# Self attention in one pipeline of 64 units instead of two halves of 32

**Profiler page.** The page is one execution under the profiler, slowest core; times in us unless marked ns, Lnnn a source line. Parts: engine busy times, 40 slices in busy tenths (PEclk is TensorE's granted clock), DMA queues, the critical chain, the costliest instruction groups (busy, mean ns, idle before and its releaser), DMA issues. The chain is left out here.

```text
span 1601.8 us, 19509 instructions
## 1 busy us (share of the span) xinstructions
PE 1223.7 (76%) x6812; PEld 787.6 (49%) x6812; DVE 985.8 (62%) x2407; ACT 624.8 (39%) x1048; POOL 440.7 (28%) x342
## 2 busy tenths in 40 slices
PE   4786996993799973799975795588588977776984
PEld 3343775772444442444434553354466665564433
DVE  2763897898677747677745564555455553566644
ACT  1464443442256542256542353245222221331660
POOL 1222554562035442034442133204210000003112
PEclk8698997996699997689997577767879885776995
DMA  5211002001934100924100720280010000001100
GB/s 170 52 41 61 19 1 79 1 1 48 281 68 91 40 1 1 303 65 112 48 1 14 230 60 1 59 224 20 3 43 16 1 1 1 12 12 39 34 20 26
DMA packets 56655, 92.03 MB, mean 57 GB/s; under 512 B 14255, under 2 KB 19711, under 8 KB 56047
## 3 DMA queue, kind: packets, MB, share of 16 engines
q1 hardware_dynamic: 56559, 90.80, 20.9%
HBM read 56.03 MB, written 27.49 MB: 52 GB/s over the span
## 5 line engine op out<-in xcount | busy, mean ns | idle before, releaser
L286 POOL TENSOR_TENSOR rstd<-var_eps,consts 128x4 f32<-128x4 f32 (+1 forms) x50 | 49.8, 1003 | 470.1 <-DVE var_eps L268 470.1
L311 PE MATMUL banks<-consts,x_norm 128*128 128x128 f32 x144 | 36.0, 405 | 150.9 <-DVE x_norm L293 147.3
L311 PEld LDWEIGHTS banks<-consts,x_norm 128*128 128x128 f32 x144 | 23.7, 202 | 166.1 <-DVE x_norm L293 158.8
L929 DVE TENSOR_REDUCE s1b_score_max<-banks 128x1 f32<-128x512 f32 x128 | 82.6, 685 | 29.2 <-PE banks L914 28.9
L929 DVE TENSOR_REDUCE s1a_score_max<-banks 128x1 f32<-128x512 f32 x128 | 82.6, 686 | 29.0 <-PE banks L914 28.8
L991 ACT ACTIVATE s1a_weights<-banks 128x512 f32<-128x512 f32 x128 | 70.1, 594 | 49.7 <-PE banks L981 49.1
L991 ACT ACTIVATE s1b_weights<-banks 128x512 f32<-128x512 f32 x128 | 70.1, 594 | 49.6 <-PE banks L981 49.1
L1007 POOL TENSOR_TENSOR s1a_masked<-s1a_weights,consts 128x512 f32<-128x512 f32 x32 | 41.0, 1280 | 118.8 <-ACT s1a_weights L991 118.8
L1007 POOL TENSOR_TENSOR s1b_masked<-s1b_weights,consts 128x512 f32<-128x512 f32 x32 | 41.0, 1280 | 118.4 <-ACT s1b_weights L991 118.4
L317 ACT ACTIVATE normT_hi<-banks 128x512 fp32r<-128x512 f32 x36 | 21.1, 594 | 121.4 <-PE banks L311 121.4
L914 PE MATMUL banks<-s1b_k_stack,s1b_q_stack 96*128 96x512 f32 x128 | 58.2, 470 | 5.0 <-DVE s1b_score_max L929 3.0
(11 more groups left out here) (591 smaller groups left out, 3566.9 us busy)
## 6 DMA issues: line engine op xcount, KB each, us to landing
qk_scratch<-s1a_weights SPq DMA_DIRECT2D x32, 256.0 KB, 3.5
qk_scratch<-s1b_weights SPq DMA_DIRECT2D x32, 256.0 KB, 3.2
s1a_q_stack<-qk_scratch SPq DMA_DIRECT2D x24, 256.0 KB, 4.5
s1a_k_stack<-qk_scratch SPq DMA_DIRECT2D x24, 256.0 KB, 6.7
s1b_q_stack<-qk_scratch SPq DMA_DIRECT2D x24, 256.0 KB, 4.5
s1b_k_stack<-qk_scratch SPq DMA_DIRECT2D x24, 256.0 KB, 6.4
w1a_q_stack<-qk_scratch SPq DMA_DIRECT2D x24, 256.0 KB, 4.4
w1b_q_stack<-qk_scratch SPq DMA_DIRECT2D x24, 256.0 KB, 4.5
```

What stands on the lines that cost most here:

```text
L286: g.tensor_tensor(c.rstd[0:p, a], c.ve[0:p, a], c.K("half", 0, self.each, p), ALU.pow).then_inc(self.s_rstd, 1)
L311: mm = pe.transpose(bank[:, t * P:(t + 1) * P], self.core.n[:, NT * u + t, :], self.core.K("ident"))
L929: ins = v.tensor_reduce(self.t.mx[:, n % 2, t, lane:lane + 1], bank, AX, ALU.max)
```

**Timings so far.**

- median of 3 runs: 1605.67 us (1603.92 to 1606.46)
- profiled execution: 1603.41 us
- its span: 1601.8 us
- mean granted TensorE clock: 0.811 of full speed
- busy TensorE: 1223.7 us, 76% of the span
- busy VectorE: 985.8 us, 62%
- busy ScalarE: 624.8 us, 39%
- busy GpSimd: 440.7 us, 28%

**Computes.**

```python
# H, D, C1 = 16, 32, 128; x: (4, 512, 128)
def _mha(x, y, wq, wk, wv, ..., causal):
    xn, yn = _ln(x, lnx_g, lnx_b), _ln(y, lny_g, lny_b)
    q = jnp.einsum('bsc,hcd->bhsd', xn, wq)
    k = jnp.einsum('btc,hcd->bhtd', yn, wk)
    v = jnp.einsum('btc,hcd->bhtd', yn, wv)
    a = jax.nn.softmax(jnp.einsum('bhsd,bhtd->bhst', q, k) * D ** (-0.5), axis=-1)
    if causal:
        a = a * (jnp.arange(t)[None, :] <= jnp.arange(s)[:, None])   # masked after the softmax
    o = jnp.einsum('bhst,bhtd->bhsd', a, v).transpose(0, 2, 1, 3).reshape(..., H * D)
    x_out = x + o @ li1_w + li1_b
    h = jax.nn.gelu(_ln(x_out, ln3_g, ln3_b) @ li2_w + li2_b, approximate=False)
    return x_out + h @ li3_w + li3_b
x = _ln(xx, ln1_g, ln1_b)
x = x + _mha(x, x, a1_..., causal=True)
x = _ln(x, ln2_g, ln2_b)          # the cross attention of layer 1 follows
```

**Modification.** The two blocks become one of 64 units over all four samples, with one barrier less. Before the first unit only the first sample is normed and only steps 0, 1 and 2 are projected, written and read. Everything else is placed between units of a neighbouring sample (`side`, `mid`): the norms, the transposes, the projections of queries, keys and values of the next sample, and the output product, the feed-forward network and the last norm of the sample before. Steps from the fourth on are projected one at a time, each written to DRAM and read back just behind. The norm of the input and the gain that follows are fused (`gains`), and two chained norms become one with another epsilon. Score blocks of a later step begin one unit earlier than before. The transposed maxima use the ring of the exponentials instead of a bank of their own, and that bank (`R`) carries the side work. A GELU and a return to the table of exponentials stand between units once a sample. The core of the diff:

```diff
--- before.py
+++ after.py
@@ -212,8 +212,8 @@
         self.D = Ring([one(2), one(3)], self.sem("D_full"), self.sem("D_free"))
         narrow = self.kind == "narrow"
         self.O = Ring([one(4), one(7 if narrow else 6)], self.sem("O_full"), self.sem("O_free"))
-        if narrow:
-            self.R = Ring([one(6)], self.sem("R_full"), self.sem("R_free"))
+        if narrow or self.kind == "self":
+            self.R = Ring([one(6 if narrow else 7)], self.sem("R_full"), self.sem("R_free"))
         if self.kind:
             self.S = Ring([one(5)], self.sem("S_full"), self.sem("S_free"))
         if self.kind == "attention":
...
+class Moments:
...
+    def gains(self, v, ch, u, dst, src, name):
+
+        v.wait_ge(self.s_rstd, u + 1)
+        for i in range(NT):
+            ins = v.scalar_tensor_tensor(dst[:, i, :], src[:, i, :], self.mean(i), self.core.R(name + "g"),
+                                         ALU.subtract, ALU.mult)
+        ch.link(ins)
+        for i in range(NT):
+            ins = v.scalar_tensor_tensor(dst[:, i, :], dst[:, i, :], self.scale(i), self.core.R(name + "b"),
+                                         ALU.mult, ALU.add)
+        return ins
...
+def block_self(core):
+
+
+    STEPS, UNITS, PER = 4 * PAIR, 16 * PAIR, 16
+    core.half(None)
+    scale = DH ** -0.5
...
+        xn, xt = core.toks(core.n, 0), core.toks(core.n, 1)
+        nh, nl, th, tl = core.nh4[:, 0, :], core.nl4[:, 0, :], core.nh4[:, 1, :], core.nl4[:, 1, :]
...
+        def place(i):
+
+            return i + sum(PER * u + 8 < i for u in range(1, PAIR))
+
+        def place_hidden(u):
+            return place(PER * (u + 1) + 8) + 1 if u < PAIR - 1 else UNITS + PAIR - 1
+
...
+        def stage(n, kind, part):
+            if n < 3:
+                return p[:, n, 2 * kind + part, :].bitcast(F32R)
+            return (core.nl4 if part else core.nh4)[:, 2 + kind, :]
+
+        def landed(eng, n):
+            for sem in s_q, s_k:
+                eng.wait_ge(sem[n % 3], 48 * (n // 3 + 1))
+
+        def written(eng, n, kinds=(0, 1)):
+            for kind in kinds:
+                eng.wait_ge(s_out[kind][n % 2], 32 * (n // 2 + 1))
+
+        value_units = (6, 7, 10, 13)
+
+        def proj_ring(n):
+            return Q if n < 3 else b.R
+
+        Q = Ring([core.psum[:, 4, :], core.psum[:, 6, :]], b.sem("Q_full"), b.sem("Q_free"))
+
+        def turn_ring(u):
+            return b.R if u else Q
+
+        def pieces(i):
+
+            n, kt = divmod(i, 4)
+            n, first = (n + 1, 8 + 4 * kt) if kt < 2 else (n + 2, 4 * kt - 8)
+            return [(n, k // 4, k % 4) for k in range(first, first + 4)] if n < STEPS else []
+
...
+            def side(u, k):
+                if u + 1 < PAIR:
+                    if k == 2:
+                        turn(u + 1)
+                    if k in value_units:
+                        project_values(u + 1, value_units.index(k))
+                if k % 4 < 2 and (k < 4 or u + 1 < PAIR):
+                    project(4 * u + 3 + k // 4, k % 2)
+                if u:
+                    if k == 3:
+                        out(u - 1)
+                    if k == 6:
+                        turn_out(u - 1)
+                    if k == 8:
+                        widen(u - 1)
+                    if k == 10:
+                        narrow(u - 1)
+
+            turn(0)
+            for n in range(2):
+                for kind in range(2):
+                    project(n, kind)
+            for kt in range(NT):
+                project_values(0, kt)
+            for kind in range(2):
+                project(2, kind)
+            for piece in everything(0):
+                scores(piece)
+            turn_max(0)
+            for piece in everything(1)[:8]:
+                scores(piece)
+            Q.done(pe, item(2, 1))
+            for i in range(UNITS):
+                todo = pieces(i)
+                after_gelus = i > PER and i % PER == 9
+                if after_gelus:
+                    for piece in todo:
+                        scores(piece)
+                    sums(i - 1)
+                    values(i - 1)
+                    todo = []
+                for lane in range(4):
+                    exps(i, lane)
+                    if todo:
+                        scores(todo[lane])
+                    if lane == 1 and i % 4 == 2 and i // 4 + 1 < STEPS:
+                        turn_max(i // 4 + 1)
+                    if lane == 1 and i and not after_gelus:
+                        sums(i - 1)
+                    if lane == 3 and i and not after_gelus:
+                        values(i - 1)
+                side(*divmod(i, PER))
+            sums(UNITS - 1)
+            values(UNITS - 1)
+            out(PAIR - 1)
+            turn_out(PAIR - 1)
+            widen(PAIR - 1)
+            narrow(PAIR - 1)
 
...
+            def mid(u, k):
+
+                if k % 4 in (1, 2) and (k < 4 or u + 1 < PAIR):
+                    project(4 * u + 3 + k // 4, k % 4 - 1)
+                if k == 3 and u + 1 < PAIR:
+                    lo(u + 1)
                 if u:
+                    if k == 7:
+                        out_lo(u - 1)
+                    if k == 11:
+                        narrow(u - 1)
+
+            def side(u, k):
+                if u and k == 4:
+                    tail.apply(v, u - 1, xt, x_out(u - 1)).then_inc(s_tn, 1)
+                if u + 1 < PAIR:
+                    if k == 0:
+                        inner_stats(u + 1)
+                    if k == 1:
+                        norm.apply(v, u + 1, xn, x1(u + 1)).then_inc(s_n, 1)
+                    if k in value_units:
+                        project_values(u + 1, value_units.index(k))
+                if u + 2 < PAIR:
+                    if k == 14:
+                        outer.vector(v, u + 2, x(u + 2))
+                    if k == 15:
+                        inner(u + 2)
+                if u:
+                    if k == 3:
+                        out(u - 1)
+                        out_stats(u - 1)
+                    if k == 11:
+                        last_stats(u - 1)
+                    if k == 12:
+                        last.gains(v, ch, u - 1, x1(u - 1), x1(u - 1), "ln2")
+
...
+            for i in range(UNITS):
+                n, kt = divmod(i, 4)
+                todo = pieces(i)
+                for piece in todo[:2]:
+                    largest(piece)
+                mid(*divmod(i, PER))
+                for piece in todo[2:]:
+                    largest(piece)
+                if kt == 1 and n + 1 < STEPS:
+                    negate(n + 1)
+                if kt == 2 and n + 1 < STEPS:
+                    max_rows(n + 1)
+                if kt == 2 and n:
+                    divide(n - 1)
+                side(*divmod(i, PER))
...
+            def write(n):
+                u, m = divmod(n, 4)
+                for kind in range(2):
+                    proj_ring(n).done(sp, item(n, kind))
+                    for part in range(2):
+                        sp.dma_start(core.qkd[u, kind, m, part], f32(stage(n, kind, part)))\
+                            .then_inc(s_out[kind][n % 2], 16)
+
+            def read(n):
+                u, m = divmod(n, 4)
+                written(sp, n)
+                if n >= 3:
+                    b.A.read(sp, ("st", 4 * (n - 3) + 3, 3))
+                for kind in range(2):
+                    stack, sem = ((qs, s_q), (ks, s_k))[kind]
+                    for g, part in enumerate((0, 1, 0) if kind else (0, 0, 1)):
+                        sp.dma_start(f32(stack[32 * g:32 * g + 32, n % 3, :, :]),
+                                     core.qkd[u, kind, m, part].rearrange("(q d) n -> d q n", q=4)).then_inc(sem[n % 3], 16)
+
+            write(0)
+            write(1)
+            read(0)
+            write(2)
+            read(1)
+            read(2)
+            for n in range(3, STEPS):
+                write(n)
+                read(n)
 
 ```

More of the change, by code:

```diff
@@ L1851, in block_experts0, with __init__, mean, scale @@
         block_experts0_half(core, h)
[L1854 to L1864, removed]
-        sb = core.sb(mem, b.name + "_")
[L1866 to L1875, removed]
-        s_ones = b.sem("ones")
+class Moments:
+    def __init__(self, b, name, slot, twice=False):
+        self.core, self.twice = b.core, twice
+        self.at = slice(NT * slot, NT * slot + NT)
+        self.s_st = b.sem(name + "_st")
+        self.s_mv = b.sem(name + "_mv")
+        self.s_var = b.sem(name + "_var")
+        self.s_rstd = b.sem(name + "_rstd")
+    def mean(self, i):
+        t = self.at.start + i
+        return self.core.mv[:, t, 0:1]
+    def scale(self, i):
+        t = self.at.start + i
+        return self.core.rstd[:, t:t + 1]
+    def vector(self, v, u, src):
+        c, at = self.core, self.at.start
+        for i in range(NT):
+            ins = v.bn_stats(c.st[:, at + i, :], src[:, i, :])
+        ins.then_inc(self.s_st, 1)
```

(270 more changed lines are left out.)

157 lines of the change are left out of this document (148 added, 9 removed).

**After the run.** Faster: a run takes 0.92% less time than it did.

The changed kernel takes 1591.5 us (median of 9 runs, 1583.74 to 1594.54) against 1605.67 us before: a ratio of 0.9908, with a 95% interval of 0.9884 to 0.9933. It is faster by 14 us, where 68 us were forecast.

The account below looks back on a forecast made before the run. TensorE, busy 96% of the pipeline at 4.17 us a unit, was taken to set its pace. Head 48, units 347 and tail 33 give 428 us against 495.5, 68 us less: kernel 1538 us, range 1500 to 1575.

Parts of the forecast that it names:

- units of 347: The 64 units of self attention's pipeline: 64 x 4.17 us plus 60 us moved work plus 20 us waiting, 347 us.
- No engine is near full in head and tail, so one of each less saves time.: Self attention's head (74 us) and tail (41 us) are short dependent steps and waits; TensorE holds 42 of the head's 74.
- Some 20 us of TensorE's time a sample, 60 us for three.: Head and tail work of three samples, moved between the units, costs about 20 us of TensorE a sample, 60 us.
- 20 us for VectorE and TensorE waiting on each other.: In the units, VectorE rises from 2.9 to about 4.3 us a unit, close to TensorE; 20 us added for waits.
- stacks landing late: In the units, a step's six reads come 6 us late at 13 steps: 78 us, kernel 1616 us; chance of slower 0.05.
- Head and tail.: Self attention's one remaining head and one tail, each for one sample: head put at 48 us, tail at 33 us.

**Why the prediction was wrong.**

The direction was right and the size was not: 68 us were forecast and 14 us came. By stretches, the forecast was a head of 48, units of 347 and a tail of 33 us, 428 in all. The trace after shows 52.9, 386.7 and 38.1, 477.7 in all. So 39.7 of the 49.7 us that the forecast missed lie in the units, 5 each in head and tail.

The main cause of the measured outcome: one head and one tail less save 138 us, but the 64 units grow by 120 us, from 266.5 to 386.7. Of these, 61 us are the moved work itself, as forecast. The other 59 us, where 20 us had been put, are 41 us more idle time of TensorE, most of it waiting for VectorE, and 18 us more for the units' own matmuls, most of it at a lower clock. About half of these 59 us, 29, come from three small copies a step on VectorE that the change moved from the fourth unit of a step to the third, to where GpSimd is working. Moved back alone, with every instruction kept, the units take 358.0 us and the kernel 1563.7 us, a ratio of 0.9759 (0.9731 to 0.9787) to the kernel before, against 0.9908 (0.9884 to 0.9933) for the change as made.

- **"No engine is near full in head and tail, so one of each less saves time."** Right. Heads and tails fell from 229 to 91 us.
- **"Some 20 us of TensorE's time a sample, 60 us for three."** Right as a size: counting each matmul from the end of the one before it, the moved work is 68.6 us in the units, and 7.6 us of it stood in units already, so 61 us. But the time cannot be had back at that price: with more than half of that work left out, the units fell by 5.6 us only (the kernel to 1574.0 us), because TensorE's idle time grew by 13 us and the units' own matmuls took 19 us longer, at a clock of 0.88 instead of 0.95.
- **"20 us for VectorE and TensorE waiting on each other."** This is the step that failed: the term measured 59 us. TensorE's idle time in the units rose from 9.4 to 50.4 us, 41 us, and the units' own matmuls took 18 us longer. Of these, some 4 us are 16 more score blocks that stand in the units (an estimate, at 0.27 us for one in the kernel before); the others go with a granted clock of 0.95 over the units against 0.98 before; behind the longest wait, 4.5 us, it was 0.50. The forecast added up VectorE's time as measured in the kernel before, where a copy took 417 ns, and looked at the sum, 4.3 us a unit (it came to 4.6), not at which instruction stands in front of which. After the change 26 of the 48 copies overlap GpSimd and take 1249 ns, the other 22 take 417. With three quarters of the columns of GpSimd's work left out, and nothing of VectorE's, the copies are at 423 ns (median), VectorE is busy 248 instead of 293 us and the units take 351 us. So the copies were lengthened by GpSimd, and TensorE's score blocks, which need banks that VectorE has emptied, stood behind them. A sign of it stood in the kernel before: an instruction of VectorE that negates the maxima took 923 ns where it overlapped GpSimd and 178 where it did not.
- **The way in which it could have been slower, stacks landing late.** It did not happen: a key stack's read lands in 6.2 us as before (6.3), and no wait of TensorE in the units is on a DMA.
- **Head and tail.** Each was sized 5 us too small.

With the copies moved back the units are at 358 us against the 347 that were forecast, so this one cause explains 29 of the 39.7 us there. The other 11 lie in the same term: in that run the moved work is again 61 us, TensorE's idle time is 33.3 us, 24 more than before, and the units' own matmuls take 7 us more, so 31 us against the 20. What these remaining waits come from was not tested. The GELU's two table loads between units are not it: leaving them out took 2.3 us off the units.

The Trainium skill, page "SBUF — State Buffer", section "Who interferes with whom", says that VectorE's copies and casts can run in a mode that uses the port pair that GpSimd needs, and that whichever of the two starts second is blocked until the first has ended. The trace agrees: in the fifteenth unit of a sample three copies that take 1.25 us by themselves took 4.00 us and ended at 612.78, just behind GpSimd's additions, which ended at 612.50. The same section says that a reduction does not contend; here the row maxima stay at 684 ns in the mean, as before (686).

**What to carry to other kernels.**

An instruction's time belongs to its place: before an instruction of VectorE is moved, look at the shortest and the longest time of its line and at what GpSimd does at the new place, since a copy of 417 ns took 1249 on average and up to 1506 beside GpSimd. The engine with the most instructions need not be the one that is late: while TensorE waited for the lengthened copies, 38 us less work for it gave 5.6 us back, and 16.4 us once these copies and two GpSimd additions stood elsewhere. When the parts of a forecast sum all wait on each other, ask of each wait which small instruction stands in front of it in the queue.

**What the runs showed of the hardware that was not expected.**

Less work for TensorE went with a lower granted clock: with 38 us of side work left out, the clock over the units went from 0.95 to 0.88, while TensorE's idle time rose from 50.4 to 63.4 us, and the units' own matmuls took 19 us longer. The other way round, moving three copies took 17 us of idle time away (50.4 to 33.3) and 12 us of busy time as well (336.3 to 324.7, clock 0.95 to 0.99) though not one matmul was dropped.
